# An expert layer whose odd columns two blocks share on TensorE, with the third matrix read in place

**Profile.** The page is one execution under the profiler, slowest core; times in us unless marked ns, Lnnn a source line. Parts: engine busy times, 40 slices in busy tenths (PEclk is TensorE's granted clock), DMA queues, the critical chain, the costliest instruction groups (busy, mean ns, idle before and its releaser), DMA issues.

```text
span 358.9 us, 8171 instructions
## 1 busy us (share of the span) xinstructions
PE 311.8 (87%) x2360; PEld 256.1 (71%) x2360; DVE 251.2 (70%) x562; ACT 190.2 (53%) x483; POOL 231.7 (65%) x199
## 2 busy tenths in 40 slices
PE   0696974979999999997999969999999999999960
PEld 0443322556685675856898969999999999999950
DVE  7929994798798898988674625766666666766630
ACT  2754678663958768586244424444444444444420
POOL 7700003780787888888756386868686868688673
PEclk9998798998999999999699978999999999999995
DMA  7999120431444536355172543545353545355330
GB/s 219 329 388 321 37 60 22 134 100 42 120 65 129 98 96 138 57 136 89 54 109 23 64 50 44 62 56 68 48 74 44 68 59 63 52 58 67 52 33 2
DMA packets 45158, 33.47 MB, mean 93 GB/s; under 512 B 6885, under 2 KB 41549, under 8 KB 44877
## 3 DMA queue, kind: packets, MB, share of 16 engines
q0 software_dynamic: 16624, 10.57, 23.1%
q1 hardware_dynamic: 26333, 21.57, 21.3%
q10 hardware_dynamic: 2176, 1.05, 1.0%
HBM read 15.68 MB, written 17.93 MB: 94 GB/s over the span
## 4 chain that ended last, share of the span: by engine, by line
PE 30%; POOL 23%; issue 17%; DMA 12%; DVE 7%; ACT 5%; POOLq 5%; ACTq 0%; SPq 0%; DVEq 0%
POOL sorted_rows L476 11%; PE bank L1309 10%; DMA out<-work 8%; PE bank L1334 5%; POOLq L506 4%; POOL out L463 4%; POOL out L511 4%; PE bank L1181 3%; POOL work L449 2%; PE bank L1244 2%; POOL work L491 2%; DVE work L808 1%; DMA work<-sorted_rows 1%; PE bank L1134 1%; DMA out<-xnT 1%
## 5 line engine op out<-in xcount | busy, mean ns | idle before, releaser
L511 POOL DMA_INDIRECT out<-work x71 | 116.0, 1634 | 40.4 <-DMA out<-work 16.9
L1309 PE MATMUL bank<-work 128*128 128x128 f32 x852 | 117.7, 279 | 0.4 <-ACT work L707 0.4
L476 POOL DMA_INDIRECT sorted_rows<-rows,dest x64 | 72.4, 1131 | 59.3 <-DVE dest L916 40.6
L1309 PEld LDWEIGHTS bank<-work 128*128 128x128 f32 x852 | 108.6, 195 | 1.0 <-ACT work L707 0.6
L1334 PE MATMUL bank<-acc,work 128*128 128x128 f32 x426 | 59.9, 277 | 0.6 <-ACT work L727 0.6
L1064 DVE TENSOR_TENSOR work<-bank,work 128x384 f32<-128x384 f32 x71 | 39.5, 556 | 26.6 <-PE bank L1309 25.8
L727 ACT ACTIVATE work<-bank,work 128x128 f32<-128x128 f32 x71 | 26.1, 368 | 59.5 <-PE bank L1334 59.5
L1334 PEld LDWEIGHTS bank<-acc,work 128*128 128x128 f32 x426 | 54.0, 194 | 0.7 <-issue 0.7
L808 DVE SCALAR_TENSOR_TENSOR work<-work,w_conv 128x512 f32<-128x512 f32 x72 | 50.6, 747 | 2.5 <-ACT work L563 1.9
L1046 DVE COPY work<-w_exp 128x682 f32 x71 | 38.4, 541 | 16.6 <-issue 15.4
L719 ACT ACTIVATE work<-bank 128x384 f32<-128x384 f32 x71 | 34.9, 491 | 22.8 <-PE bank L1309 22.8
(11 more groups left out here) (156 smaller groups left out, 425.2 us busy)
## 6 DMA issues: line engine op xcount, KB each, us to landing
sorted_rows<-work SPq DMA_DIRECT2D x9, 520.0 KB, 6.6
work<-sorted_rows SPq DMA_DIRECT2D x71, 65.0 KB, 2.0
work<-ecum_rows SPq DMA_DIRECT2D x16, 128.0 KB
out<-in_u SPq DMA_DIRECT2D x16, 128.0 KB, 3.0
work<-work SPq DMA_DIRECT2D x16, 128.0 KB, 2.4
out<-xnT POOLq DMA_DIRECT2D x16, 128.0 KB, 3.8
w_exp<-in_w1T SPq DMA_DIRECT2D x1, 1364.0 KB
w_exp<-in_w2T SPq DMA_DIRECT2D x1, 1364.0 KB
```

Source lines behind the costliest of these rows:

```text
L476: gp.indirect_dma_start(out=sorted_rows, out_offset=bass.IndirectOffsetOnAxis(ap=dest[:, s, r:r + 1], axis=0), in_=rows[:, r, :], in_offse ...
L511: gp.indirect_dma_start(out=token_rows, out_offset=bass.IndirectOffsetOnAxis(ap=xin[w][:, D + 1:D + 2].bitcast(U32), axis=0), in_=yo[w], i ...
L1309: t = pe.matmul(to[:, P * k:P * k + P], weights[:, P * k:P * k + P], x, start=True, stop=True)
```

**Starting point.**

| what | us |
|---|---|
| median of 3 runs | 359.18 |
| the profiled execution, its own time | 360.63 |
| its span in the trace | 358.9 |
| TensorE (PE) busy | 311.8 (87%) |
| VectorE (DVE) busy | 251.2 (70%) |
| GpSimd (POOL) busy | 231.7 (65%) |
| ScalarE (ACT) busy | 190.2 (53%) |
| L1309, products of the first two matrices, 852 records | 117.7 |
| L1334, products of the third matrix, 426 records | 59.9 |
| L511, the 71 indirect transfers, busy | 116.0 |
| L511, idle of GpSimd just before them | 40.4 |

**Task.**

```python
# HIDDEN = int(2 / 3 * 4 * 128) = 341, NUM_EXPERTS = 8, TOP_K = 2; u is (2, 2048, 128)
x = L0_attn_u
xn = _layernorm(x, axis=-1)
...
logits = jnp.einsum('nc,ec->ne', xt, gate_w)
top_vals, top_idx = jax.lax.top_k(logits, TOP_K)
top_w = jax.nn.softmax(top_vals.astype(jnp.float32), axis=-1).astype(x.dtype)
...
h1 = jnp.einsum('nc,ehc->enh', xt, w1)
h2 = jnp.einsum('nc,ehc->enh', xt, w2)
act = jax.nn.silu(h1) * h2
expert_out = jnp.einsum('enh,ech->enc', act, w3)
out = jnp.einsum('ne,enc->nc', route, expert_out)
...
x = x + _L0_attn_ref(xn, ...) + _L0_ffn_ref(xn, ...)
```

**Change tried.** The 341 columns of each of the first two matrices are laid out as 256, 64 and 21 columns. The two 64-column pieces form one product of 128 columns, whose upper half (that of the second matrix) VectorE reads from partitions 64 to 127. The two 21-column pieces, padded to 32 each, form one product of 64 columns; two blocks, one after the other, write theirs to the two halves of one bank, and one silu on ScalarE and two small products on VectorE follow for the pair. So a block has 2 + 1 + 2 + 1 products of the first two matrices where it had 6, and one of them has 64 columns.

The third matrix is not copied: TensorE reads it from `w_exp` at an offset from registers, which it loads for every two blocks. Its product for block j comes after the first products of block j+2 (before: j+1), since it needs the pair's rest. ScalarE scales block j's result in its step j+3, after that step's silu and row copy (before: in step j+1). `xg`, `w12` and `am` have 4 buffers where they had 2; `xin` and `yo` keep 8. The weights come in 4 more transfers.

```diff
+        CUT, REST, LAST = 2 * P, P // 2, P // 4
+        MID, END = 2 * CUT, 2 * (CUT + REST)
+        WE = END + 2 * LAST
+        EW = WE + HC * D
...
-        w3c = [acc[:, HC * v:HC * v + HC, :].rearrange("p c d -> p (c d)") for v in range(2)]
...
+        w12 = [decay[:, WE * v:WE * v + WE] for v in range(4)]
+        am = [decay[:, 4 * WE + HP * v:4 * WE + HP * v + HP] for v in range(4)]
...
-        xg = [carve([P]) for _ in range(2)]
+        xg = [carve([P]) for _ in range(4)]
         s1 = [carve([HP]) for _ in range(2)]
-        am = [carve([HP]) for _ in range(2)]
+        s1r = [carve([P]) for _ in range(2)]
         yo = [carve([D]) for _ in range(R8)]
-        w12 = [carve([2, HP]) for _ in range(2)]
...
+        rest_bank = [bank[7], bank[4]]
...
-            sp.dma_start(w_exp_v[:, :, 0:HID], w1T).then_inc(wts_moe, 16)
-            sp.dma_start(w_exp_v[:, :, HID:2 * HID], w2T).then_inc(wts_moe, 16)
+            for h, wT in enumerate((w1T, w2T)):
+                for at, lo, hi in ((CUT * h, 0, CUT), (MID + REST * h, CUT, CUT + REST)):
+                    sp.dma_start(w_exp_v[:, :, at:at + hi - lo], wT[:, :, lo:hi]).then_inc(wts_moe, 16)
             sp.wait_ge(w3_zero, 1)
+            for h, wT in enumerate((w1T, w2T)):
+                at = END + LAST * h
+                sp.dma_start(w_exp_v[:, :, at:at + HID - CUT - REST], wT[:, :, CUT + REST:]).then_inc(wts_moe, 16)
             for k in range(HC):
                 m = min(P, HID - k * P)
-                sp.dma_start(w_exp_v[0:m, :, 2 * HID + D * k:2 * HID + D * k + D],
+                sp.dma_start(w_exp_v[0:m, :, WE + D * k:WE + D * k + D],
                              w3T[k * P:k * P + m]).then_inc(wts_moe, 16)
...
-            def evac_rows(i, w):
-                v = w % 2
+            def evac_rows(g, w):
+                i = R8 * g + w
                 act.wait_ge(m_T, i + 1)
-                if from_(i, 2):
-                    act.wait_ge(m_h2, i - 1)
-                act.activation(xg[v], bank[2][:, 0:P], ACT.Copy).then_inc(m_xg, 1)
+                if from_(i, 4):
+                    act.wait_ge(m_h3, pairs_before(g, w, R8 // 2) - 1)
+                act.activation(xg[w % 4], bank[2][:, 0:P], ACT.Copy).then_inc(m_xg, 1)
             evac_rows(0, 0)
             mamba(QUADS - 2, 0)
@@ -718,13 +736,23 @@
                         act.wait_ge(m_a, j - 1)
                     act.activation(s1[v], bank[v][:, 0:HP], ACT.Silu).then_inc(m_s, 1)
                 if before(j + 1, BLOCKS):
-                    evac_rows(j + 1, w + 1)
-                if from_(j, 1):
-                    o = (w - 1) % R8
-                    act.wait_ge(m_o, j)
-                    if from_(j, R8 + 1):
-                        act.wait_ge(m_out[o], 16 * (g + 1 if w >= 1 else g))
+                    evac_rows(g if w < R8 - 1 else g + 1, (w + 1) % R8)
+                if from_(j, 3):
+                    o = (w - 3) % R8
+                    act.wait_ge(m_o, j - 2)
+                    if from_(j, R8 + 3):
+                        act.wait_ge(m_out[o], 16 * (g + 1 if w >= 3 else g))
                     act.activation(yo[o], bank[3][:, 0:D], ACT.Copy, scale=xin[o][:, D:D + 1]).then_inc(m_yo, 1)
+                if before(j, BLOCKS) and (v == 1 or fixed(j) and j == BLOCKS - 1):
+                    k = w // 2 % 2
+                    n = pairs_before(g, w, R8 // 2)
+                    act.wait_ge(m_h3, n + 1)
+                    if from_(j, 4):
+                        act.wait_ge(m_a2, n - 1)
+                    last = fixed(j) and j % 2 == 0
+                    act.activation(s1r[k][0:P // 2 if last else P, :], rest_bank[k][0:P // 2 if last else P, 0:P],
+                                   ACT.Silu).then_inc(m_s2, 1)
             moe(0, 0)
             squares(QUADS - 1)
@@ -732,7 +760,7 @@
             copy_square_rows(QUADS - 1)
             moe(0, 2)
             mamba(QUADS - 1, 1)
-            rolled(act, BLOCKS + 1, R8 + 1, 2, R8, moe, done=3)
+            rolled(act, BLOCKS + 3, R8 + 3, 4, R8, moe, done=3)
...
+            ve_.memset(w_exp_v[:, :, END:WE], 0.0)
...
             def fetch(g, w):
                 j = R8 * g + w
-                v = w % 2
                 if w % 2 == 0:
                     n = min(2, BLOCKS - j) if fixed(j) else 2
                     _, offs[:] = nc.values_load_multi_w_load_instructions(
-                        expert_off[0:1, bass.ds(R8 * g + w, n)], engines=[mybir.EngineType.DVE],
+                        expert_off[0:1, bass.ds(R8 * g + w + 2, n)], engines=[mybir.EngineType.DVE],
                         min_val=0, max_val=(E - 1) * EW,
                         skip_runtime_bounds_check_because="VectorE has clamped the expert to 0 .. E - 1")
-                if from_(j, 2):
-                    ve_.wait_ge(m_h2, j - 1)
-                ve_.tensor_copy(w12[v][:, :, 0:HID], w_exp[:, bass.ds(offs[w % 2], 2 * HID)].rearrange(
-                    "p (k n) -> p k n", k=2)).then_inc(m_w, 1)
-
-            def fetch_w3(g, w):
+                if from_(j, 4):
+                    ve_.wait_ge(m_h3, pairs_before(g, w, R8 // 2) - 1)
+                ve_.tensor_copy(w12[w % 4], w_exp[:, bass.ds(offs[w % 2], WE)]).then_inc(m_w, 1)
+            def activate(g, w):
                 j = R8 * g + w
-                if from_(j, 2):
-                    ve_.wait_ge(m_o, j - 1)
-                ve_.tensor_copy(w3c[w % 2], w_exp[:, bass.ds(offs[w % 2] + 2 * HID, HC * D)]).then_inc(m_w3, 1)
-
-            def activate(g, w):
-
-                j = R8 * g + w
-                o = 1 - w % 2
+                o, f = 1 - w % 2, (w - 1) % 4
                 ve_.wait_ge(m_h2, j)
                 ve_.wait_ge(m_s, j)
-                if from_(j, 3):
-                    ve_.wait_ge(m_o, j - 2)
-                ve_.tensor_tensor(am[o], bank[5 + o][:, 0:HP], s1[o], ALU.mult).then_inc(m_a, 1)
+                if from_(j, 5):
+                    ve_.wait_ge(m_o, j - 4)
+                ve_.tensor_tensor(am[f][:, 0:CUT], bank[5 + o][:, 0:CUT], s1[o][:, 0:CUT], ALU.mult)
+                ve_.tensor_tensor(am[f][0:P // 2, CUT:HP], bank[o][P // 2:P, CUT:HP], s1[o][0:P // 2, CUT:HP],
+                                  ALU.mult).then_inc(m_a, 1)
+                if o == 1 or fixed(j) and j == BLOCKS:
+                    n = pairs_before(g, w + 1, R8 // 2)
+                    k = ((w - 2) // 2 if o == 1 else (w - 1) // 2) % 2
+                    ve_.wait_ge(m_s2, n)
+                    for h in range(2 if o == 1 else 1):
+                        f = (w - 2 + h) % 4 if o == 1 else (w - 1) % 4
+                        c = P // 2 * h
+                        t = ve_.tensor_tensor(am[f][P // 2:P // 2 + 32, CUT:HP], rest_bank[k][c + 32:c + 64, 0:P],
+                                              s1r[k][c:c + 32, :], ALU.mult)
+                    t.then_inc(m_a2, 1)
             def moe(g, w):
                 j = R8 * g + w
@@ -1069,21 +1104,15 @@
                     fetch(g, w)
                 if from_(j, 1):
                     activate(g, w)
-                if before(j, BLOCKS):
-                    fetch_w3(g, w)
...
-            def hidden(to, x, weights):
-                for k in range(HC):
-                    t = pe.matmul(to[:, P * k:P * k + P], weights[:, P * k:P * k + P], x, start=True, stop=True)
-                return t
+            offs = []
             def moe(g, w):
                 j = R8 * g + w
                 v = w % 2
+                x, wt = xg[w % 4], w12[w % 4]
+                if v == 0 and from_(j, 2):
+                    n = min(2, BLOCKS + 2 - j) if fixed(j) else 2
+                    _, offs[:] = nc.values_load_multi_w_load_instructions(
+                        expert_off[0:1, bass.ds(R8 * g + w, n)], engines=[mybir.EngineType.PE],
+                        min_val=0, max_val=(E - 1) * EW,
+                        skip_runtime_bounds_check_because="VectorE has clamped the expert to 0 .. E - 1")
                 if before(j, BLOCKS):
                     pe.wait_ge(m_xg, j + 1)
                     if from_(j, 2):
                         pe.wait_ge(m_s, j - 1)
+                        pe.wait_ge(m_a, j - 1)
                     pe.wait_ge(m_w, j + 1)
-                    hidden(bank[v], xg[v], w12[v][:, 0]).then_inc(m_h1, 1)
+                    for k in range(2):
+                        pe.matmul(bank[v][:, P * k:P * k + P], wt[:, P * k:P * k + P], x, start=True, stop=True)
+                    pe.matmul(bank[v][:, CUT:HP], wt[:, MID:END], x, start=True, stop=True).then_inc(m_h1, 1)
                     if before(j + 1, BLOCKS):
                         turn_rows(g if w < R8 - 1 else g + 1, (w + 1) % R8)
-                    if from_(j, 2):
-                        pe.wait_ge(m_a, j - 1)
-                    elif j == 0:
+                    if fixed(j) and j == 0:
                         pe.wait_ge(v_ye, HEADS * QUADS)
-                    hidden(bank[5 + v], xg[v], w12[v][:, 1]).then_inc(m_h2, 1)
```

(73 more changed lines are left out.)

**Forecast.** The prediction took GpSimd's chain of indirect transfers to bound the expert stage, slightly ahead of TensorE. It added 2.4 us for later first results to 359.2 us, giving 361.6 us, range 355 to 367 us.

**Effect.** Slower: a run takes 17.0% more time than it did.

The changed kernel took 420.66 us (419.97 to 423.29, 4 runs) against 360.03 us before (358.75 to 361.95, 4 runs): a ratio of 1.170, 95% interval 1.166 to 1.175. Times given here are medians of all runs of a kernel, while a ratio and its interval leave out its slow executions, of which there were two among the ten runs of experiment 5 and one among the ten of experiment 6.

What follows compares the result with a forecast made beforehand.

Steps and rivals of the forecast that it cites:

- That moving results later costs only a start: Expert stage: third product and scaling come later, some 2.5 to 3 us in all; afterwards GpSimd's pace holds.
- the "nothing" that it gave: Expert stage: no time was entered for waits at expert changes reaching TensorE through the eight row buffers.
- Register loads on TensorE mostly hidden: Expert stage, TensorE: its register loads were estimated as mostly hidden, with no term in the sum.
- a way to about 367 us: Rival: register loads stall TensorE or the row buffers run dry; no own chance, slower by over 1% had 0.39.
- The packed pair frees 0.1 us a block: Expert stage, TensorE: half a product less for each block frees 0.1 us, 7 us over 71 blocks.
- GpSimd's chain sets the end, so a quicker TensorE gains nothing: Expert stage: GpSimd's transfers take 2.16 us a block against TensorE's 2.12, so almost none of 7 us comes back.
- The first transfers come 2.4 us later: Start of expert stage: third transfer, mixer's last piece and fourth transfer each come some 2.4 us later.
- The ring of eight row buffers loses its slack, given nothing: Expert stage: the row buffers lose slack, so waits at expert changes reach TensorE; no time entered.

Runs made afterwards that it cites:

- experiment 5: Kernel before the change, with the third product's third piece (hidden columns 256 to 340) left out: 359.29 us, ratio to before 0.998.
- experiment 6: Changed kernel with the scaling at the head of ScalarE's step, and the third product's third piece left out: 360.19 us, ratio to before 1.001.

**Why the prediction was wrong.**

It forecast 361.6 us and got 420.66. These are its steps.

- **That moving results later costs only a start.** This is the step that failed, and the main cause of the outcome. The prediction counted the later third product and the later scaling as latency, 2.4 us once, and had it that afterwards GpSimd's pace holds. A term for TensorE waiting on the scaling in each block does not stand in its sum; the "nothing" that it gave was for another wait, that for row buffers. It overlooked that the third product of the next block may not start until the scaling has emptied the bank. That wait stood in the kernel before as well, and cost nothing there: the scaling came right after its product and ended 0.8 us before the next third product. In the changed kernel the scaling stands behind the silu of a later block, and so closes a loop through TensorE and ScalarE in each block: first product, silu (0.49 us), row copy (0.27), scaling (0.37), third product. The time for two blocks rose from 4.24 to 6.23 us, and TensorE stood idle 31.6 us ahead of the third product. With only the scaling moved to the head of ScalarE's step the kernel took 363.49 us: 57 of the 61 us came back. Without any register loads on TensorE the late scaling cost 32 us (394.85 against 362.94 us), and with them it also exposed the loads.

- **Register loads on TensorE mostly hidden.** True only under a condition. With the late scaling, taking them away brought 26 us (420.66 to 394.85 us, one run); with the early scaling, 0.5 us (363.49 to 362.94), no more than the runs scatter. The prediction had named a stall by them as a way to about 367 us; it came, but through the late scaling. In the changed kernel TensorE issues the third product only when the scaling is done, so the load behind it begins late: at the load the next first product came 1.32 us after the third product's start, where it was 0.77 us with the early scaling. There no gap shows at the load, so it must be passed while older products still run. By the Trainium skill ("TensorE: Matmul & The Clock Gate", Architectural detail: the array is 16× 32×32, not 1× 128×128) TensorE's queue holds 64 instructions; the traces agree in that the gap at the load vanishes as soon as nothing holds TensorE at a wait ahead of it, but they don't show the depth.

- **The packed pair frees 0.1 us a block.** Wrong. The prediction took the means of runs of 16 records, where one 64-column record costs 0.078 us against 0.128. Here a run has 4 records, between full products. Measured with the scaling early: 0.54 us for the group ahead of the pair, 0.37 for the pair and 0.77 for the group behind it; with two full products in its place 0.44, 0.45 and 0.67. The packing costs 0.12 us for two blocks where it was to save 0.2, so TensorE had 4.35 us of work for two blocks where it had 4.24 before the change. The Trainium skill ("TensorEngine Tiling (Array Packing)", Key Properties) says "Mode switching requires drain"; the trace agrees in that 0.1 us was lost on either side of the pair, though no run shows that a drain is the cause.

- **GpSimd's chain sets the end, so a quicker TensorE gains nothing.** Right for the kernel before: with one of TensorE's ten products for each block left out it took 359.29 us, ratio 0.998 (0.994 to 1.002), and TensorE's waits for row loads rose from 3.6 to 14.2 us. That TensorE is not the limit is shown by this; that GpSimd is, is read from the trace, where results lay ready for 3.0 to 5.4 us before their transfers started, and a quicker GpSimd was not tried. But the prediction leaned on this step for everything else: if GpSimd paces, the rest doesn't matter. GpSimd led by hardly anything (2.17 us a block, 145.2 us over 67, against TensorE's 2.12), so a loop of 3.1 us on TensorE took the end over at once.

- **The first transfers come 2.4 us later.** Right in kind, not in size or cause: the third came 3.3 us and the fourth 3.7 us later, and with the scaling moved forward it was 0.5 and 0.95 us. So most of this came from the late scaling too, and little from the third product's place one block later. This is the small part of the outcome, 3.7 of 59.7 us in the spans; the other 56.0 us lie between the fourth transfer and the last.

- **The ring of eight row buffers loses its slack, given nothing.** Right in kind, and hidden behind the main cause. With the scaling moved forward, results had been ready for only 0.8 to 3.2 us when their transfers started (from the twelfth transfer on), where it was 3.0 to 5.4 us before the change. From 206 to 360 us TensorE's waits for rows rose from 3.6 to 6.0 us, but 5.7 us of that is a single wait, for the rows of the twelfth block, whose buffer comes free with the fourth transfer, where the same wait took 3.2 us before; it is not at an expert change.

The kernel with the early scaling is still about 4 us slower than the one before (363.49 against 359.41 us on the same chip), and this is explained only in part. By the spans it is 2.7 us: 0.95 us before the fourth transfer and 1.7 us over the 67 that follow. Of these 1.7 us, 1.1 come in the last four transfers: the lag behind the kernel before is 1.6 us at the 67th and 2.7 us at the last. There two third products stand alone at the end, where it was one, and each waits 0.65 us for a scaling (before: 0.55 us once). With the third product's third piece left out as well, the kernel took 360.19 us (ratio to before 1.001), and the 67 transfers took 144.6 us instead of 147.0. So with its slack gone the stage does depend on TensorE, at 4.35 us for two blocks. How much of the rest comes from the longer way through the eight buffers stays open, as their number was not varied.

**What to carry to other kernels.**

When work is reordered in a software pipeline, follow each "buffer is free" wait around the loop once and add up what stands on it, not only the "data is ready" waits: an evacuation of a single output bank that is put behind another operation of its engine can turn a free wait into the period. Put the evacuation that a full engine waits for first in its step. Before a packed or narrow product is counted as half, take its price from a run as short as the one planned, the neighbours included. And when two engines are almost equally full, less work on the slightly quicker one can be worth nothing, while a stall on it shows in the time as soon as it is longer than the small lead.

**What the runs showed of the hardware.**

- Two float32 products of 64 columns in alternate halves, two records each, took 0.37 us against 0.45 us for two of 128 columns, but the groups of products ahead of and behind them each took 0.1 us longer. In the mixer stage of the kernel before, where 16 such records stand in a row, one cost 0.078 us against 0.128 us for a full one. In these two places, the long run saved and the single pair did not; lengths between them were not tried.
- Addresses in registers on TensorE's moving operand, loaded for every two blocks, cost nothing measurable (363.49 against 362.94 us) while TensorE was not held at a wait, and 26 us over 71 blocks when it was.
- The profile can name the wrong releaser where several waits stand together: in the changed kernel 22 transfers that it puts down to a landing started within 0.9 us of the end of their own scaling, like 30 others that it doesn't.
- A way round the loop by a second half of the same bank was not tried. The Trainium skill ("PSUM — Partial Sum Buffer", PSUM bank collisions raise a hardware error) says that two engines that touch one bank in the same group of 32 partitions at once collide even on different bytes; no run here shows it.
